# A graph network's first attention takes in the step planes and part of the adjacency's counts

**Profile.** One profiled execution on the slowest core, in us unless ns is written; L12 is line 12 of the kernel. 1 busy time (PEld: TensorE's weight loads), 2 busy tenths in 40 slices (PEclk: granted clock), 3 DMA queues, 4 the chain that ended last, 5 costly groups with the idle time before them and its releaser, 6 DMA issues.

```text
span 3227.7 us, 42971 instructions
## 1 busy us (share of the span) xinstructions
PE 1875.9 (58%) x13470; PEld 1558.8 (48%) x13502; DVE 2163.9 (67%) x4919; ACT 1347.0 (42%) x3209; POOL 1670.5 (52%) x1763
## 2 busy tenths in 40 slices
PE   2576777766655652665549943554555555551794
PEld 1466666665555542634434433554554555541343
DVE  2489999975566655769990075777777777776204
ACT  1333333343333421315540015777777777771002
POOL 0577777777777751000001224777777777773021
PEclk7777777777777766875559976777777777775897
DMA  3656666656556621004455412444434444342551
GB/s 92 209 184 192 190 188 189 189 188 189 187 187 187 189 89 37 1 1 125 134 161 214 150 41 69 121 119 115 126 114 116 125 115 125 115 115 68 208 191 48
DMA packets 237534, 435.96 MB, mean 135 GB/s; under 512 B 61417, under 2 KB 165186, under 8 KB 234962
## 3 DMA queue, kind: packets, MB, share of 16 engines
q1 hardware_dynamic: 157628, 259.31, 22.4%
q0 software_dynamic: 68992, 168.64, 20.4%
q10 hardware_dynamic: 10774, 6.13, 0.8%
HBM read 271.31 MB, written 162.63 MB: 134 GB/s over the span
## 4 chain that ended last, share of the span: by engine, by line
PE 29%; POOL 27%; DVE 22%; issue 15%; DMA 4%; SPq 2%; ACT 1%; DVEq 0%; POOLq 0%; ACTq 0%
POOL zone L715 17%; PE ps L1221 9%; POOL zone L677 7%; PE ps L1031 6%; PE ps L1092 5%; DVE zone L1840 5%; DVE zone L1841 2%; DMA zone<-h_d,zone 2%; PE ps L1043 2%; DVE zone L1536 1%; DVE zone L1946 1%; PE ps L1184 1%; DVE zone L1533 1%; POOL zone L723 1%; PE ps L1056 1%
## 5 line engine op out<-in xcount | busy, mean ns | idle before, releaser
L677 POOL DMA_INDIRECT zone<-kv_d,T_ends x830 | 789.5, 951 | 353.7 <-issue 250.1
L715 POOL DMA_INDIRECT zone<-h_d,zone x744 | 702.3, 944 | 253.0 <-issue 217.3
L1252 PE MATMUL ps<-zone 128*128 128x132 f32 x3150 | 508.8, 338 | 459.9 <-ACT zone L906 459.9
L1252 PEld LDWEIGHTS ps<-zone 128*128 128x128 f32 x3150 | 496.5, 249 | 472.2 <-ACT zone L906 451.1
L901 ACT ACTIVATE zone<-zone 128x128 f32<-128x128 f32 x1600 | 473.3, 387 | 9.7 <-DMA zone<-src_rows_d 9.7
L1031 PE MATMUL ps<-R,zone 128*128 x1664 | 298.3, 354 | 209.0 <-issue 191.7
L1031 PEld LDWEIGHTS ps<-R,zone 128*128 128x128 f32 x1664 | 279.8, 262 | 221.1 <-issue 221.1
L1221 PE MATMUL ps<-zone 128*128 128x512 bf16 (+1 forms) x1472 | 304.7, 366 | 95.5 <-DVE zone L1854 94.2
L702 POOL DMA_INDIRECT sums_d<-hb,sum_to_i x40 | 38.8, 970 | 568.3 <-ACT hb L879 558.5
L1092 PE MATMUL ps<-zone 128*128 128x136 f32 x1664 | 272.0, 321 | 45.7 <-issue 43.8
L1092 PEld LDWEIGHTS ps<-zone 128*128 128x128 f32 x1664 | 244.0, 220 | 74.5 <-issue 61.2
(11 more groups left out here) (458 smaller groups left out, 2796.3 us busy)
## 6 DMA issues: line engine op xcount, KB each, us to landing
zone<-adj_d SPq DMA_DIRECT2D x18, 3200.0 KB, 10.9
parts_d<-zone SPq DMA_DIRECT2D x104, 544.0 KB, 3.8
state_att<-zone SPq DMA_DIRECT2D x62, 884.0 KB, 3.9
adj_d<-zone SPq DMA_DIRECT2D x18, 1600.0 KB, 7.6
zone<-labels_d SPq DMA_DIRECT2D x52, 512.0 KB, 6.5
zone<-kv_d,T_ends POOLq DMA_INDIRECT x830
zone<-h_d,zone POOLq DMA_INDIRECT x744
zone<-src_rows_d ACTq DMA_DIRECT2D x66, 64.0 KB, 2.9
```

Source lines behind the costliest of these rows:

```text
L677: nc.gpsimd.indirect_dma_start(out=ring_slots[:, h % RING, at, :], out_offset=None, in_=kv_d, in_offset=bass.IndirectOffsetOnAxis(ap=edge_ ...
L715: nc.gpsimd.indirect_dma_start(out=gathered[b][:, j * w:(j + 1) * w], out_offset=None, in_=table, in_offset=bass.IndirectOffsetOnAxis(ap=i ...
L1252: mm = nc.tensor.matmul(chosen_in[b], chosen_by[b][:, t, :], H_rows[:, t, 0:D + H2], start=(t == 0), stop=(t == NT - 1))
```

**Timings so far.**

- median of three runs: 3232.88 us
- the profiled execution: 3229.47 us, span 3227.7 us
- TensorE busy: 1875.9 us, 58%
- VectorE busy: 2163.9 us, 67%
- ScalarE busy: 1347.0 us, 42%
- GpSimd busy: 1670.5 us, 52%
- gathers of the first attention (L677): 830, 951 ns each, 353.7 us idle before them, 250.1 us of it issue
- one-hot rows of the adjacency (L1840, L1841): 148 each, 180.6 us and 84.5 us

**Task.**

```python
# layer 0: attention over the edges, 8 heads
scores = einsum(k[src], q[dst]) / sqrt(128)
a = segment_softmax(scores, dst)
ft2 = segment_sum(v[src] * a, dst)
rst = layernorm(ft2 + x); x0 = layernorm(rst + W2(prelu(W1(rst))))
# layers 1 and 3: sums over neighbours with fixed weights
out[c] = sum over edges (r -> c) of norm[r] * norm[c] * x[r]
# layer 2: attention with 4 heads, projections chosen by the node's type
```

**Change tried.** The planes are built inside groups 2 to 11 of the first attention, 256 steps at a time. From group 13 on, adjacency batches ride in the attention's groups: one in a group up to group 26, two in a group from 27 to 49, none in two groups of those; by the list `SIDE` this makes 56 batches, and the rest follow after the first layer. Their one-hot rows are made from a line of numbers in PSUM (f32) instead of the repeated bf16 line in SBUF, and their counts go through one bank (`ps[6]`), so a batch's second half waits for the first half's copy.

The old degree count (56 batches of `hist` and 16 products each) is gone: the degrees of the sources are summed from the copied counts, by two products with the identity for each batch of the adjacency, and reduced at the end. In a group, the attention's products for the sums are cut into two halves; the next group's expansions stand between and around them, and VectorE's products are cut likewise. The adjacency is stored in 74 pieces of 32 steps, and the neighbour sums read its chunks from SBUF in eight runs of 64 columns.

The tables of X, hT and hT2 lend their room to the side work, so X is loaded a second time at the end of the attention; registers with tile offsets are loaded at the head of a group.

```diff
-    HK = 16
-    HBATCHES = EBLK * 128 // HK
-    assert GROUPS <= HBATCHES <= 2 * GROUPS
-
-    NODES_AT, LABELS_AT, JOINS_AT = NT + 4, NT + 8, NT + 14
-    assert HBATCHES <= 2 * NODES_AT and JOINS_AT + 1 < GROUPS
+    NODES_AT, LABELS_AT, JOINS_AT = NT + 4, NT + 8, NT + 15
+    QUARTER = ST // 4
...
+    PIECE = 32
+    PIECES = ASTEPS // PIECE
+    UNITS_A = ASTEPS // PER_BANK
+    PLANE = 256
+    PLANES = -(-ASTEPS // PLANE)
+    PLANES_AT = 2
...
+    SIDE = [0 if g < PLANES_AT + PLANES + 1 or g in (LABELS_AT + 5, JOINS_AT + 3) or g >= GROUPS - 2 else 1 if g < NT + 2 else 2 for g in range(GROUPS)]
+    SIDE_BEFORE = [sum(SIDE[:g]) for g in range(GROUPS + 1)]
+    EARLY = SIDE_BEFORE[GROUPS]
...
+        src_hot_a = [part.take([AK // 2, 128, 2], BF16) for b in range(2)]
+        staged_a = [part.take([NT, PCOLS], BF16), Zone(hT_both).take([NT, PCOLS], BF16)]
...
+        def unit_of(i):
+
+            n, half = divmod(i, 2)
+            hots_of = (src_hot_a, col_hot_a) if n < EARLY else (src_hot_b, col_hot_b)
+            staged = (staged_a if n < EARLY else staged_b)[i * PER_BANK // PIECE % 2]
+            at = i * PER_BANK % PIECE * PAIR
+            bank = ps[6] if n < EARLY else ps[(0, 1, 2, 4)[i % 4]]
+            return n, half, hots_of[0][n % 2], hots_of[1][n % 2], staged[:, :, at:at + PAIR * PER_BANK], bank
...
+            def steps_copied(q):
+                c0, w = PLANE_COLS[q]
+                act.wait_ge(AS["stepped"], q + 1)
+                nc.scalar.copy(step_lo[:, c0:c0 + w], ps[6][:, 0:w])
+                nc.scalar.copy(step_same[:, c0:c0 + w], ps[6][:, PLANE:PLANE + w]).then_inc(AS["act_read"], 1)
...
+            def counts_kept(i):
+
+                n, half, _, _, kept, bank = unit_of(i)
+                p = i * PER_BANK // PIECE
+                act.wait_ge(AS["counted"], i + 1)
+                if i * PER_BANK % PIECE == 0 and p >= 2:
+                    act.wait_ge(AS[f"stored{p % 2}"], 16 * (p // 2))
+                nc.scalar.copy(view(kept, "p h (j d) -> p h j d", d=PAIR),
+                               view(bank[:, 0:PER_BANK * HID], "p (j h d) -> p h j d", h=NT, d=PAIR)).then_inc(AS["evicted"], 1)
...
+                for i in range(2 * SIDE_BEFORE[g], 2 * SIDE_BEFORE[g + 1]):
+                    counts_kept(i)
+                if 0 <= g - PLANES_AT < PLANES:
+                    steps_copied(g - PLANES_AT)
...
-            def degrees(n):
-                pe.wait_ge(FS["hist"], n + 1)
-                for j in range(HK):
-                    mm = nc.tensor.matmul(ps[3][:, 0:NT], lo_hot[n % 2][:, :, j], hi_hot[n % 2][:, :, j], start=False, stop=False)
-                mm.then_inc(FS["hist_used"], 1)
+            def steps_of(q):
+
+                c0, w = PLANE_COLS[q]
+                pe.wait_ge(AS["past"], q + 1)
+                if q:
+                    pe.wait_ge(AS["act_read"], q)
+                    pe.wait_ge(AS["dve_read"], q)
+                for out_of, terms in ((ps[6][:, 0:w], ((planes[0], 2),)), (ps[3][:, PLANE:PLANE + w], ((planes[1], 2),)),
+                                      (ps[3][:, 0:w], ((pair_plane, 2), (planes[3], 2))),
+                                      (ps[6][:, PLANE:PLANE + w], ((signs[:, 0:1, :], 2), (signs[:, 1:2, :], 1)))):
+                    for m, (plane, shift) in enumerate(terms):
+                        for c in range(EBLK):
+                            mm = nc.tensor.matmul(out_of, plane[:, min(c, plane.shape[1] - 1), :], past[:, c, shift:shift + w],
+                                                  start=(m == 0 and c == 0), stop=(m == len(terms) - 1 and c == EBLK - 1))
+                mm.then_inc(AS["stepped"], 1)
+
+            n_degrees = [0]
+
+            def degrees(upto, first, last):
+
+                while n_degrees[0] < upto:
+                    i = n_degrees[0]
+                    mm = nc.tensor.matmul(view(ps[3][:, 0:PER_BANK * HID], "p (h c) -> p h c", h=NT), ident_b[:, :], unit_of(i)[4], start=(i == first), stop=(i == last))
+                    n_degrees[0] += 1
+                    if i == last:
+                        mm.then_inc(AS["degrees"], 1)
+
+            def bank_read(g):
+
+                if PLANES_AT <= g < PLANES_AT + PLANES:
+                    pe.wait_ge(AS["act_read"], g - PLANES_AT + 1)
+                if SIDE_BEFORE[g + 1]:
+                    pe.wait_ge(AS["evicted"], 2 * SIDE_BEFORE[g + 1])
+
+            def counts(i):
+                n, half, src_hot, col_hot, _, bank = unit_of(i)
+                early = n < EARLY
+                first, last = (0, 2 * EARLY - 1) if early else (2 * EARLY, UNITS_A - 1)
+                if half == 0:
+                    pe.wait_ge(AS["onehots"], n + 1)
+                kept = i if early else i - 3
+                if kept > first:
+                    pe.wait_ge(AS["evicted"], kept)
+                    degrees(kept, first, last)
+                for j in range(PER_BANK):
+                    step = half * PER_BANK + j
+                    mm = nc.tensor.matmul(bank[:, j * HID:(j + 1) * HID], src_hot[:, step // 2, :, step % 2], col_hot[:, step // 2, :, step % 2], start=True, stop=True)
+                mm.then_inc(AS["counted"], 1)
+                if i == last:
+                    pe.wait_ge(AS["evicted"], i + 1)
+                    degrees(i + 1, first, last)
...
+            def group_sums(g, i):
+                h = 2 * g + i
+                pe.wait_ge(FS["weighted"], h + 1)
+                for k, (s0, n) in enumerate(UNITS):
+                    u = len(UNITS) * h + k
+                    if u >= 2:
+                        pe.wait_ge(FS["evicted"], u - 1)
+                    for j in range(n):
+                        s = s0 + j
+                        mm = nc.tensor.matmul(ps[4 + u % 2][:, j * F0:(j + 1) * F0], hot[:, i * HS + s, :], ring_slots[:, h % RING, s, D - H0:2 * D], start=True, stop=True)
+                    mm.then_inc(FS["summed"], 1)
+
             tiles_at = tiles_of(0)
-            expanded(0, 0, tiles_at)
-            expanded(0, 1, tiles_at)
+            for q in range(4):
+                expanded(0, q, tiles_at)
             for g in range(GROUPS):
...
-                expanded(g, 2, tiles_at)
-                expanded(g, 3, tiles_at)
+                more = g + 1 < GROUPS
+                if more:
+                    tiles_at = tiles_of(g + 1)
                 pe.wait_ge(FS["scored"], 2 * (g + 1))
                 if g:
                     pe.wait_ge(FS["weights"], 2 * g)
                     pe.wait_ge(FS["weighted"], 2 * g)
                 nc.tensor.transpose(ps[2][:, 0:128], view(scores0[g % 2], "p s h -> p (s h)"), ident[:, :]).then_inc(FS["turned"], 1)
-                if g + 1 < GROUPS:
-                    tiles_at = tiles_of(g + 1)
+                if more:
                     expanded(g + 1, 0, tiles_at)
-                    expanded(g + 1, 1, tiles_at)
-                if 2 * g < HBATCHES:
-                    degrees(2 * g)
                 pe.wait_ge(FS["raised"], g + 1)
                 nc.tensor.transpose(ps[2][:, 128:256], raised, ident[:, :]).then_inc(FS["back"], 1)
-                if 2 * g + 1 < HBATCHES:
-                    degrees(2 * g + 1)
+                if more:
+                    expanded(g + 1, 1, tiles_at)
+
+                if 2 < g <= NT + 2:
+                    pe.wait_ge(FS["counted"], g - 2)
+                if g == NODES_AT + 1:
+                    pe.wait_ge(PV.sem, PV["starts read"])
+                if LABELS_AT < g <= LABELS_AT + 4:
+                    pe.wait_ge(PV.sem, PV["end labels read"] + g - LABELS_AT - 1)
+                if g == JOINS_AT + 1:
+                    pe.wait_ge(PV.sem, PV["join to"])
+                for i in range(2 * SIDE_BEFORE[g], 2 * SIDE_BEFORE[g + 1]):
+                    counts(i)
+                if 0 <= g - PLANES_AT < PLANES:
+                    steps_of(g - PLANES_AT)
+                bank_read(g)
                 if 2 <= g < NT + 2:
                     past_tiles(g - 2)
                 pe.wait_ge(FS["hot"], g + 1)
-                for i in range(2):
-                    h = 2 * g + i
-                    pe.wait_ge(FS["weighted"], h + 1)
-                    for k, (s0, n) in enumerate(UNITS):
-                        u = len(UNITS) * h + k
-                        if u >= 2:
-                            pe.wait_ge(FS["evicted"], u - 1)
-                        for j in range(n):
-                            s = s0 + j
-                            mm = nc.tensor.matmul(ps[4 + u % 2][:, j * F0:(j + 1) * F0], hot[:, i * HS + s, :], ring_slots[:, h % RING, s, D - H0:2 * D], start=True, stop=True)
-                        mm.then_inc(FS["summed"], 1)
+                group_sums(g, 0)
+                if more:
+                    expanded(g + 1, 2, tiles_at)
+                    expanded(g + 1, 3, tiles_at)
+                group_sums(g, 1)
...
-            pe.wait_ge(AS["past"], 1)
-            for q, (c0, w) in enumerate(PLANE_COLS):
```

(169 more changed lines are left out.)

184 lines of the change are left out of this document (86 added, 98 removed).

**Effect.** The kernel now needs 1.1% less time.

The changed kernel takes 3190.54 us (median of four runs), the kernel before 3230.07 us in the same comparison: a ratio of 0.9888, 95% interval 0.9861 to 0.9916. It is faster by about 40 us, not by the forecast 128 us. The profiled execution of the changed kernel is the longest of its four, 3206.16 us with a span of 3204.4 us, while the three others lie between 3190.19 and 3190.82 us. So differences between the two traces add up to 23 us, not to 40.

A forecast was written before the change was run, and what follows sets the result against it. The prediction took GpSimd's gathers to set the first attention's pace and VectorE to limit the adjacency stage. It summed 3232.9 - 151 + 20 + 5 = 3107 us and predicted 3105 us, between 3068 and 3155 us.

The forecast's parts named there:

- the forecast 128 us: Whole kernel: the gain expected from the change, from 3232.9 us before to a predicted 3105 us.
- the gain: Serial path: planes (57 us) and 56 adjacency batches of 1.68 us (94 us) leave it, together 151 us.
- the cost: First attention gives back 15 to 25 us; the degrees' tail and remaining batches' extra products about 5 us.
- VectorE's work: Late attention groups: two batches add about 6.7 us to 12.4, so 19.1 us of 20 on VectorE.
- The step that failed: First attention: some groups pass 20 us, by half a microsecond on average over 50 groups, 15 to 25 us back.
- The rival named in the prediction: Attention groups: TensorE and VectorE waits make 23.2 us of every 20, 160 us, kernel near 3245 us; slower given 0.06.

**Why the gain was right and the cost wrong.**

**The main cause.** The kernel gained 40 us instead of the forecast 128 because a load of registers on TensorE, which counts as busy on no engine, stands in the round of every group of the first attention, and the work that was put beside it filled the waits that had hidden it. Each group reads 16 tile offsets into TensorE's registers. The load took 3.8 us before and 5.5 us on average in the changed kernel, where it stands ahead of the transpose of the scores. In the kernel before it cost next to nothing: GpSimd waited 2.4 us in all for a free half group of the ring that its gathers fill, and these followed each other in 20 us a group. In the changed kernel GpSimd waited 129.0 us for one, the gathers spread by 119 us, and VectorE waited for that transpose for 162.4 us in all. With the load left out of the groups, and the amount of all other work kept, the kernel took 3084.9 us instead of 3190.5 us, GpSimd's wait fell to 10.7 us, and the gathers ended 8 us after those of the kernel before. So of the loss of about 108 us (148 us given, 40 us measured) 105.7 us came back with the load gone. Part of that came with a higher granted clock of TensorE, as is told under what stays open.

**The gain was sized right.** The forecast was 57 us for the planes and 56 batches of 1.68 us, 151 us together. The traces show 57.2 us and 90.5 us, 148 us.

**VectorE's work was sized right.** The forecast took 2.28 us and at most 1.1 us for the two one-hot rows of a batch; they took 2.28 us and 0.98 us. It held that 19.1 us of VectorE's work would nearly fit into a group of 20 us. With the load gone VectorE was busy for 184 of 200 us in groups with two batches and they took 20.3 us. It does fit, if VectorE hardly waits.

**The step that failed** is the next one, "I expect some groups to pass 20 us, by half a microsecond on average". It compared VectorE's sum with the gathers' pace, and TensorE's busy time with the same 20 us, and took the rest of the group as free. The round was not added up along its waits. Groups with planes took 27.1 us on average and groups with two batches 23.8 us; the gathers spread by 119 us, 2.3 us for each of the 52 groups, where the forecast had 0.5 us. The trace of before already had the missing piece, as 191.7 us in front of TensorE's expansions, 3.7 us a group, in which nothing that counts as busy held TensorE up. The diff moved it from behind the transpose, where VectorE had scans, one-hot rows and degree counts to do meanwhile, to a place ahead of it.

**Groups with one batch hid it, the others didn't.** From group 13 to 25, with one batch each, a group took 19.7 us with the load in it: TensorE reaches the load before VectorE has the scores, so most of it is spent in a wait that is there anyway (VectorE waited 1.7 us a group for the transpose between 480 and 640 us). With planes, TensorE's 5.1 us of products and then VectorE's 4.4 us on their results, with 1.8 us for the nodes' places behind them, come one after the other in the same round, and VectorE then waited 5.0 us a group for the transpose. With two batches, TensorE comes later for its counts and their copies, VectorE is mostly done with the scores as the sums end, and most of the load stands open: VectorE waited 3.7 us a group for the transpose, and over 4 us in 13 of 22 groups. Held to one batch a group, the kernel took 3155.3 us: the late groups went back to 20.2 us, which is worth more than the 22 batches cost in the serial stage. So in the changed kernel the second batch of a late group cost about 3.5 us there, and saved 1.65 us behind it.

**What it was not.** It was not the place of the load alone: put back behind the first transpose, as the kernel before had it, it made the kernel slower by 83 us (3273.6 us). There VectorE waited 129.0 us for the weights, which come by way of a second transpose behind the load, and TensorE waited 105.1 us for the scores before it loaded. Both waits stood in the kernel before too, 107.5 us and 121.7 us, and a group still took 20 us there, without the side work. Nor was it the single bank for the counts: with two banks, and without the early degree products, the kernel took 3177.7 us, 13 us less. There a group with two batches fell only from 23.8 to 22.8 us, though TensorE's waits for the copies fell from 47.4 us to 6.9 us in all. Two rounds are nearly equally long, TensorE's own row and the one from the transpose over VectorE's work back to the next transpose; the load is in both, the copies' waits in one. The rival named in the prediction, that both engines wait for each other and eat the gain, was the right mechanism at three quarters of its price (119 us of 160), without the load, which it did not name.

The Trainium skill's page "Perfetto Trace Analysis", section "Sequencer Loop", says that an engine's sequencer pushes engine instructions into a queue and starts executing control instructions itself. If a register load is a control instruction, which the page doesn't say, the trace agrees: the load began at 1030.22 us, while the last products of the sums still ran (they ended at 1030.95 us), took 5.85 us, and the transpose's weight load started at 1036.21 us, right after it. Its page "Runtime: NRT & Kernel Launch", section "Instruction fetch mechanics", gives about 200 ns for each register of such a load even in bulk, an estimate of 3.2 us for 16; the load here reads from SBUF, and took 3.8 us, 238 ns each, in the kernel before.

**What stays open.** Why the load is longer in the changed kernel (4.6 to 6.4 us in nearly all groups against 3.8 us) was not tried. Where it stands ahead of the transpose, its record begins while the sums' last products still run; put back behind the transpose it took 3.8 us in 14 of 52 groups and 4.2 to 6.4 us in the others. A second set of registers, loaded a group ahead in one of TensorE's waits, was not tried either.

How much of the 105.7 us is the load's own length, and how much TensorE's clock, is open as well. The granted clock changes between two levels, 1.2 and 2.4 GHz, which are 0.5 and 1.0 in the profile's rows; a value between them is a mean. These are groups with planes, with the same work in each: five groups of the changed kernel, three of the version with two banks for the counts, where the load is in and no batch rides yet, and three without the load (columns: window, its length, busy us and instructions of PE, PEld, DVE, ACT and POOL, granted clock, share of the DMA engines, GB/s):

```profile
199.70:336.90 137.20, 97.97 (x645) 88.06 (x645) 85.75 (x160) 41.43 (x75) 84.76 (x90) 0.75 0.47 147
```

```profile
279.81:353.26 73.45, 49.32 (x388) 43.47 (x388) 51.17 (x96) 24.87 (x45) 43.67 (x46) 0.92 0.47 150
```

```profile
278.09:343.91 65.82, 47.81 (x388) 43.16 (x388) 51.85 (x98) 23.94 (x45) 49.84 (x53) 0.92 0.57 181
```

A group took 27.4 us at a granted clock of 0.75 with the load, 24.5 us at 0.92 with it, and 21.9 us at 0.92 without it. So about half of what these groups gained goes with the clock. From 900 to 1100 us, in late groups, the clock was 0.74 in the changed kernel, 0.82 without the load and 0.80 with one batch a group, so part of what either change gave there may be the clock's too. No run changed the one without the other.

**What to carry to other kernels.**

Free busy time is no free room: before work is moved into a loop of several engines, add up one round along its waits, with register loads and copies between engines in it, and look for "issue" in front of an engine's instructions, idle time for which the profile shows no wait. An instruction that counts as busy nowhere can cost nothing while a wait hides it, as the load of 3.8 us did in the kernel before, and cost most of its length in each round once that wait has filled up. When work is put into slack, ask for each portion what it costs there: the first batch of a group was free here, the second cost twice what it saved.

**What the runs showed that was not expected.**

- A load of 16 offsets into TensorE's registers held its queue for 3.8 us in the kernel before and for 5.5 us on average in the changed one.
- Without the loads, TensorE's granted clock in the groups with planes (200 to 320 us) was 0.97 on average, with them 0.75; TensorE was busy for about as long (86.2 and 88.0 of 120 us) and got through 747 instead of 584 products.
- The neighbour sums read their chunks in eight runs of 64 columns instead of one of 512, and the first one took 155.0 us from its first product to its last, 154.7 us before.
